# The up product of a two-expert feed-forward, on 64 instead of 128 moving tokens

## The edit

Each `up` product streams the 64 tokens of its own sequence through the expert's weights, not the tile's 128. The results of the four products lie side by side in the bank, 64 columns each, and `gelus` reads them there. Weights, their copies, the number of matmul instructions, the order and the waits are as before.

```diff
@@ gelus(t), on ACT
                 for f in range(FC):
                     for b in range(2):
-                        A(ht[:, t % HB, b, f, :], up_bank(t)[:, (b * FC + f) * P + b * S:(b * FC + f) * P + b * S + S],
+                        A(ht[:, t % HB, b, f, :], up_bank(t)[:, (b * FC + f) * S:(b * FC + f + 1) * S],
                           ACT.Gelu, bias=wsel[:, t % WS, b, O_B1 + f:O_B1 + f + 1]).then_inc(s["h_sb"], 1)
@@ up(t), on PE
-                        last = mm(up_bank(t)[:, (b * FC + f) * P:(b * FC + f + 1) * P],
-                                  wsel[:, t % WS, b, f * P:(f + 1) * P], x2t[:, t * P:(t + 1) * P],
+                        last = mm(up_bank(t)[:, (b * FC + f) * S:(b * FC + f + 1) * S],
+                                  wsel[:, t % WS, b, f * P:(f + 1) * P], x2t[:, t * P + b * S:t * P + (b + 1) * S],
                                   start=True, stop=True)
```

## What the kernel has to compute

```python
last = hidden_states[:, -1, :]
logits = gelu(last @ Wp1 + bp1) @ Wp2 + bp2
sel = argmax(softmax(logits), axis=-1)          # one expert for each sequence
w1, w2 = W1[sel], W2[sel]
h = gelu(einsum('bsh,bhf->bsf', hidden_states, w1) + b1[sel][:, None, :])
reasoned = einsum('bsf,bfh->bsh', h, w2) + b2[sel][:, None, :]
out = reasoned @ Wo + bo
x = layernorm(hidden_states + 0.3 * out)
```

## Baseline

| what | value |
|---|---|
| median of 3 runs | 309.71 us (309.39 to 311.49) |
| the profiled execution's own time | 307.29 us |
| its span in the profile | 305.5 us |
| PE busy | 276.8 us, 91% of the span, 4744 matmul instructions |
| PEld busy | 232.4 us, 76% |
| DVE busy | 233.3 us, 76% |
| ACT busy | 197.9 us, 65% |
| POOL busy | 105.4 us, 35% |
| granted TensorE clock, mean | 0.998 |

### Profiler output for the unedited kernel

The page is one execution under the profiler, slowest core; times in us unless marked ns, Lnnn a source line. Parts: engine busy times, 40 slices in busy tenths (PEclk is TensorE's granted clock), DMA queues, the critical chain, the costliest instruction groups (busy, mean ns, idle before and its releaser), DMA issues.

```text
span 305.5 us, 12028 instructions
## 1 busy us (share of the span) xinstructions
PE 276.8 (91%) x4744; PEld 232.4 (76%) x4744; DVE 233.3 (76%) x663; ACT 197.9 (65%) x425; POOL 105.4 (35%) x170
## 2 busy tenths in 40 slices
PE   8995897999999998999899999999999798989893
PEld 8974786797878787977797789768886677867671
DVE  0648486888788979897979797979797987475873
ACT  2775574576657666766667665757674947698654
POOL 4005221533343325232532344243424233112535
PEclk9999999999999999999999999999999999999999
DMA  6960038000100010001000100010000001521311
GB/s 216 176 159 2 2 111 231 22 2 19 46 1 0 17 43 2 0 17 43 0 0 17 43 0 0 17 43 0 0 17 17 2 2 41 205 107 45 136 48 53
DMA packets 18441, 14.53 MB, mean 48 GB/s; under 512 B 5640, under 2 KB 15920, under 8 KB 18416
## 3 DMA queue, kind: packets, MB, share of 16 engines
q1 hardware_dynamic: 17008, 13.25, 15.0%
q10 hardware_dynamic: 1280, 0.75, 1.1%
q0 software_dynamic: 128, 0.20, 0.2%
HBM read 8.94 MB, written 1.57 MB: 34 GB/s over the span
## 4 chain that ended last, share of the span: by engine, by line
PE 62%; issue 11%; DVE 10%; DMA 6%; ACT 4%; POOL 4%; SPq 1%; DVEq 0%; ACTq 0%; POOLq 0%
PE TR L1248 9%; PE AV L1018 7%; PE AV L1019 5%; PE AV L1020 5%; PE G L1092 4%; PE G L1026 4%; PE AV L1221 3%; PE SC L1071 3%; PE TR L1283 3%; PE TR L1026 3%; DMA rel_scratch<-rel 3%; DMA wsel<-w 2%; PE SC L1295 2%; PE G L1103 2%; DVE mx L695 2%
## 5 line engine op out<-in xcount | busy, mean ns | idle before, releaser
L574 POOL TENSOR_TENSOR p<-s,rc 128x512 f32<-128x512 f32 x32 | 33.4, 1045 | 41.6 <-DVE rc L677 41.6
L321 ACT ACTIVATE Y<-AV 128x512 f32<-128x512 f32 x48 | 28.6, 598 | 20.3 <-PE AV L1020 19.1
L1248 PE MATMUL TR<-wo,at 128*64 128x128 f32 x512 | 31.8, 276 | 2.9 <-issue 2.2
L598 POOL TENSOR_TENSOR rs<-ve,half 128x1 f32<-128x1 f32 x16 | 8.8, 552 | 68.0 <-DVE ve L841 68.0
L1248 PEld LDWEIGHTS TR<-wo,at 128*64 128x64 f32 x512 | 27.8, 137 | 5.7 <-issue 3.5
L565 POOL TENSOR_TENSOR kbd<-ktb,headmask 128x256 f32<-128x256 f32 x32 | 19.0, 616 | 32.7 <-DVE s L700 32.7
L1018 PE MATMUL AV<-xhi,whi 128*128 128x256 f32 x96 | 29.9, 312 | 0.1
L401 ACT ACTIVATE pt<-TR 128x512 f32<-128x512 f32 x32 | 17.5, 595 | 17.8 <-PE TR L1026 17.8
L1019 PE MATMUL AV<-xlo,whi 128*128 128x256 f32 x96 | 26.8, 280 | 0.0
L1020 PE MATMUL AV<-xhi,wlo 128*128 128x256 f32 x96 | 26.8, 279 | 0.0
L326 ACT ACTIVATE V<-AV 128x512 f32<-128x512 f32 x23 | 13.7, 597 | 13.5 <-PE AV L1020 12.8
(11 more groups left out here) (195 smaller groups left out, 752.4 us busy)
## 6 DMA issues: line engine op xcount, KB each, us to landing
wsel<-w SPq DMA_DIRECT2D x14, 257.0 KB, 2.5
xt_in<-in_xT SPq DMA_DIRECT2D x7, 192.0 KB, 2.4
ctxt<-in_ctxT SPq DMA_DIRECT2D x8, 128.0 KB, 2.3
xk<-in_x SPq DMA_DIRECT2D x8, 128.0 KB, 2.2
w<-in_W SPq DMA_DIRECT2D x1, 1024.0 KB
wsel<-in_W2T SPq DMA_DIRECT2D x1, 1024.0 KB
out_x<-x SPq DMA_DIRECT2D x16, 64.0 KB, 1.5
w<-in_Wq SPq DMA_DIRECT2D x2, 256.0 KB, 4.1
```

Of the source, the lines that this page charges most:

```text
L321: A(Y[:, :, u, :], y_bank(u).rearrange("p (a t) -> p a t", a=2), ACT.Copy).then_inc(s["y_sb"], 1)
L574: pl.tensor_tensor(p1[:, js, :, :].rearrange("p j b k -> p (j b) k"), s1[:, js, :, :].rearrange("p j b k -> p (j b) k"), rc1[:, js, :].rea ...
L1248: last = mm(TR[b * S:(b + 1) * S, 0, 0:D], at[:, j // 4, j % 4, b, :], wo[:, 4 * (j // 4 ^ b) + j % 4, :], start=(j == 0), stop=(j == J - 1))
```

## Forecast, written ahead of the run

It took the feed-forward from about 257 us as a chain alternating between TensorE and transfers, ACT and DVE. 68 up matmuls x 25 ns is 1.7 us, counted as 1.3 us off 309.7 us: 308.4 us, range 306.8 to 309.9 us.

## Timing with the edit

The edit cost 5.9% of the run time.

The changed kernel took 330.81 us, median of 4 runs (326.28 to 331.98, at mean clocks of 0.896 to 0.913), against 309.67 us for the kernel before, also 4 runs (309.39 to 311.49). The ratio is 1.0586, with a 95% interval of 1.0491 to 1.0681: slower. (The ratio leaves out the two runs that lie over 1.5% above the kernel's fastest, the profiled one among them, so it is not the quotient of the medians.) The profiled execution took 331.98 us, with a span of 330.2 us and a mean granted TensorE clock of 0.896, where before had 0.998.

The account below looks back on a forecast made before the run.

Parts of the forecast that it names:

- everything but the up products keeps its time: Feed-forward: ACT, DVE and the transfers keep their pace between 267 and 290 us; only up matmuls get shorter.
- The sum: Feed-forward chain: 68 up matmuls x 25 ns is 1.7 us, counted as 1.3 us because some meet other waits.
- The slower case: Weight transfer at 286 us: earlier downs move stores onto it, 4.4 instead of 2.35 us, columns save nothing; 311.7 us.
- The saving of a matmul: Up matmuls with 64 columns instead of 128: 25 ns each, an estimate between 42 ns and nothing.
- a line through 128 and 256 columns: Up matmul step: straight line through 136 and 220 ns gives 94 ns for 64 columns, saving 42 ns.
- the 4-column routing product: Routing product with full weights: step near 140 ns (90 to 190), so weights set the pace and the saving is nothing.
- 68 of 128 up matmuls lie on the chain: Feed-forward: 30 after the transfer landing at 261.5 us, 8 at 277 us, 30 after the transfer at 286 us.

## Review

### Why the prediction was wrong

It said 308.4 us, a small gain (range 306.8 to 309.9 us); the kernel took 330.81 us instead of 309.67 us.

The main cause: with 64-column up products TensorE's granted clock falls from 1.00 to 0.50 (2.4 to 1.2 GHz) in the feed-forward and stays there to the end. From the first up product on, the profiled execution took 64.0 us instead of 44.7 us; one tile of up and down went from 2.05 to 3.57 us. In all three kernels in which the last up products are narrow with nothing beside them (the changed one, one that streams 64 columns but leaves each result where the kernel before has it, and one that does so from tile 5 on), each trace shows the fall, at 275, 294 and 291 us, and every run of them took 317 us or more. No trace of a kernel whose last up products are 128 wide shows it in the feed-forward before TensorE's work is done. With three extra float32r products of 256 columns beside the narrow ones in each tile, three of four runs, on another chip, took 310.8 to 311.2 us (the kernel before 309.71 to 313.5 us there), and the fourth 320.91 us. The size of the loss goes with the time of the fall: with the results left at their old places the one run took 318.47 us, 8.2 us over the kernel before and not 21. Why the clock fell some 18 us earlier in the changed kernel, and whether the packed results have a part in that, is not shown.

The step that failed is that everything but the up products keeps its time. The sum has a saving and nothing else, every term of it at full clock; the profile before showed 1.00 to the end of TensorE's work, and the prediction took that as given, not as something that the removed columns help to hold. What their removal does to the clock was put at nothing without a reason, and it cost 19.4 us from the first up product to the end. The slower case that it named, a store that delays a weight transfer (311.7 us), was the wrong mechanism: after, no up product waited for a weight transfer.

The saving of a matmul was mis-sized too: 25 ns, taken between a line through 128 and 256 columns (42 ns) and the 4-column routing product (nothing). At full clock eight up matmuls go from 0.89 us (265.07 to 265.96 us before) to 0.84 us (269.88 to 270.72 us after), 6 ns each. The line began at 136 ns a matmul, read from a group of eight that took 1.09 us up to the next products; the group of 0.89 us has 111 ns. With 68 of them on the chain, as the prediction counted, the whole gain at full clock would have been about 0.4 us, an estimate. The routing product was nearer the truth: the loading of the 128x128 weights, which did not change, sets most of the pace, and halving the columns from 128 to 64 saves little. The Trainium skill, TensorE: Matmul & The Clock Gate, section "Back-to-back issue gap", says that in a stream of weight loads and matmuls both set the spacing; the 0.89 and 0.84 us agree.

That 68 of 128 up matmuls lie on the chain was read well for the kernel before; after, the chain from 266 us on holds 120 of them, most at half clock, since TensorE is then what the others wait for.

What stays open is what the chip counts. The packing of the results in the bank is not needed, as the clock fell with the old places too, and not enough, as the runs with the three extra float32r products had it and three of four ran at mean clocks of 0.983 to 0.989. Nor is a wait just before the fall: with narrow products from tile 5 on it fell after TensorE was busy 7.00 us of 7.00, and a kernel with wide products there kept it through waits of 0.97 us. Busy time does not explain it: two extra products of 2 columns in each tile, which load full weights, beside the narrow up products made it fall sooner, and the kernel took 345.3 us. Nor do columns over time in any simple way: four such products beside the wide up products left a tile 2,576 columns in 2.94 us, fewer for the time than the 2,048 in 1.89 us of a narrow tile just ahead of the fall, and no fall showed in the feed-forward of its trace, nor in the times and mean clocks of its four runs (319.6 to 322.9 us, 0.976 to 0.986). Waits may play a part where columns were put back beside the narrow products: both profiled falls there came behind waits of 1.58 and 1.89 us for expert weights, but no run took these waits away.

The page TensorE: Matmul & The Clock Gate of the Trainium skill, section "What's actually happening", says that a monitor sets the clock by how busy TensorE has been, with two states. The two levels agree with 0.50 and 1.00 here. As a rule on the profile's busy time it does not: after 266 us the kernel with narrow up products and two of 2 columns was busy 14.00 us of 14.00 at 0.50, and the measurement decides.

### What to carry to other kernels

Treat the granted clock as something that the work itself holds, not as a constant: before trimming "useless" columns from products in a stage that TensorE bounds, compare what the trimming can save at full clock (here 6 ns a matmul, some 0.4 us) with what the stage costs at half clock (here 19 us). When a kernel slows with the same instructions on every engine, look at the clock by slices first; if TensorE's busy time grows in operations that nobody touched, the clock is the likely reason. Where full weights are loaded for each product, going from 128 to 64 columns saved 6 ns of 111 here, and the wide products were worth keeping for the clock alone.

### What the runs showed of the hardware that was not expected

- The half clock persisted for 45 us and more in which TensorE was busy throughout (275 to 320 us after; 266 to 330 us in the kernel with narrow up products and two extra ones of 2 columns in each tile).
- In the profiled execution of the changed kernel the clock fell twice in the start-up as well (26 to 33 and 53.5 to 60 us) and came back; the kernel before ranged from 307.3 to 313.5 us with mean clocks of 0.993 to 0.968.
- Two float32 products of 2 columns, added to the four up products of a tile with 128 columns, cost about 0.4 us at full clock: with full weights a nearly empty product costs almost as much as one with 128 columns (the four take about 1.00 us).
